# The order of scores, score units and value blocks inside a key tile of an attention loop

## What was changed

Only the order of TensorE's pieces in the loop's tiles changes. In a tile with three units it was score, unit, score, unit, score, score, block, unit and becomes score, score, unit, score, unit, score, block, unit. In a tile with two units it was score, score, unit, score, block, score, unit and becomes score, score, score, unit, block, score, unit. The pieces, their buffers and the orders of the other engines stay.

```diff
             if kind != "loop":
                 return "ssssV"
-            return "sMsMssVM" if j in (0, 2, 3, 5, 7, 8, 10, 12) else "ssMsVsM"
+            return "ssMsMsVM" if j in (0, 2, 3, 5, 7, 8, 10, 12) else "sssMVsM"
```

## The computation

```python
# T = 2048 tokens of 256, S = 1601 context rows of 256, 16 heads of 16; two layers, each:
scores = jnp.einsum('bhqd,bhkd->bhqk', q, k) / jnp.sqrt(jnp.float32(dh))   # q, k with rope in layer 0
attn = jax.nn.softmax(scores, axis=-1)
x = jnp.einsum('bhqk,bhkd->bhqd', attn, v)
...
x = x + attention(layernorm(x), ctx)
x = x + mixture_of_experts(layernorm(x))    # 8 experts, 2 chosen per token
```

## Baseline

| what | value |
|---|---|
| median of three runs | 2271.65 us (2265.66 to 2272.48) |
| the profiled execution, its own time | 2274.39 us |
| its span in the trace | 2272.6 us |
| TensorE matmul busy | 1909.4 us, 84% |
| VectorE busy | 1600.2 us, 70% |
| ScalarE busy | 1189.5 us, 52% |
| chain that ended last, by engine | PE 55%, DVE 17%, issue 16%, POOL 6%, ACT 4% |
| granted TensorE clock from 420 to 800 us | 1.00 |

### One profiled run, no edit

One profiled execution on the slowest core, in us unless ns is written; L12 is line 12 of the kernel. 1 busy time (PEld: TensorE's weight loads), 2 busy tenths in 40 slices (PEclk: granted clock), 3 DMA queues, 4 the chain that ended last, 5 costly groups with the idle time before them and its releaser, 6 DMA issues.

```text
span 2272.6 us, 37602 instructions
## 1 busy us (share of the span) xinstructions
PE 1909.4 (84%) x13100; PEld 1149.2 (51%) x13100; DVE 1600.2 (70%) x2300; ACT 1189.5 (52%) x2211; POOL 448.2 (20%) x399
## 2 busy tenths in 40 slices
PE   7568798989898879998889898888888699888880
PEld 3244333333333268886543333333333699788880
DVE  8477688788888055556878878888861665788882
ACT  4204577777777922222057777777777211344440
POOL 0420000000000005542200000000000204355545
PEclk9757899999999979998579999999999799999995
DMA  6695100000000080000300000000002205111113
GB/s 167 198 137 68 28 16 8 16 8 15 8 15 1 6 110 19 28 0 7 97 8 16 8 15 8 15 8 15 8 2 97 73 8 180 33 45 46 46 37 115
DMA packets 68953, 98.79 MB, mean 43 GB/s; under 512 B 10138, under 2 KB 47906, under 8 KB 68706
## 3 DMA queue, kind: packets, MB, share of 16 engines
q1 hardware_dynamic: 65762, 88.74, 16.7%
q0 software_dynamic: 3072, 8.39, 1.1%
HBM read 66.74 MB, written 33.31 MB: 44 GB/s over the span
## 4 chain that ended last, share of the span: by engine, by line
PE 55%; DVE 17%; issue 16%; POOL 6%; ACT 4%; DMA 2%; SPq 0%; DVEq 0%; POOLq 0%; ACTq 0%
PE ps L691 17%; PE ps L727 12%; PE ps L665 9%; DVE MXC L1450 8%; PE ps L827 4%; PE ps L828 4%; PE ps L829 4%; DVE VHH L1687 3%; ACT PR L1030 3%; POOL HL L1294 3%; DVE M L1489 2%; PE ps L680 2%; PE ps L656 2%; DMA KSTK<-k_parts 1%; POOL YG L1343 1%
## 5 line engine op out<-in xcount | busy, mean ns | idle before, releaser
L1030 ACT ACTIVATE PR<-ps 128x512 f32<-128x512 f32 (+1 forms) x1664 | 877.4, 614 | 302.4 <-PE ps L727 302.1
L1450 DVE TENSOR_REDUCE MXC<-ps 128x2 f32<-128x800 f32 (+1 forms) x896 | 842.9, 988 | 152.4 <-PE ps L665 149.5
L665 PE MATMUL ps<-KSTK,QST 62*128 62x400 f32 (+1 forms) x1792 | 404.2, 409 | 113.0 <-DVE MXC L1450 112.9
L727 PE MATMUL ps<-QST,KSTK 64*128 64x512 f32 (+1 forms) x1664 | 472.4, 420 | 14.3 <-issue 7.3
L691 PE MATMUL ps<-PR,VG 128*32 128x512 f32 (+1 forms) x3328 | 451.6, 615 | 15.0 <-ACT PR L1030 9.8
L665 PEld LDWEIGHTS ps<-KSTK,QST 62*128 62x128 f32 x1792 | 194.2, 187 | 402.3 <-DVE MXC L1450 354.3
L727 PEld LDWEIGHTS ps<-QST,KSTK 64*128 64x128 f32 (+1 forms) x1664 | 222.2, 184 | 197.1 <-ACT PR L1030 166.0
L1231 POOL COPY VG<-V 128x768 f32 (+1 forms) x64 | 32.0, 529 | 850.2 <-PE ps L691 850.2
L827 PE MATMUL ps<-VXH,VWH 128*128 128x256 f32 x624 | 177.7, 285 | 9.3 <-DVE VHF L1682 5.1
L828 PE MATMUL ps<-VXL,VWH 128*128 128x256 f32 x624 | 178.3, 286 | 0.0
L829 PE MATMUL ps<-VXH,VWL 128*128 128x256 f32 x624 | 177.8, 285 | 0.0
(11 more groups left out here) (188 smaller groups left out, 2603.9 us busy)
## 6 DMA issues: line engine op xcount, KB each, us to landing
QST<-q_parts SPq DMA_DIRECT2D x192, 64.0 KB
RES<-in_w SPq DMA_DIRECT2D x24, 512.0 KB, 10.1
q_parts<-PARTS SPq DMA_DIRECT2D x16, 512.0 KB, 3.6
k_parts<-PARTS SPq DMA_DIRECT2D x16, 401.0 KB, 3.4
x_by_slot<-in_zeros SPq DMA_DIRECT2D x1, 5888.0 KB, 91.4
XROWS<-x_by_slot SPq DMA_DIRECT2D x23, 256.0 KB, 2.7
y_by_slot<-YROWS SPq DMA_DIRECT2D x23, 256.0 KB, 2.1
KSTK<-k_parts SPq DMA_DIRECT2D x6, 800.5 KB
```

What stands on the lines that cost most here:

```text
L665: last = nc.tensor.matmul(ps[:, bank + odd_head, 0:w], QST[row:row + NROWS, kq * (HG // 2) + h, 128 * qt:128 * qt + 128], KSTK[row:row + N ...
L727: nc.tensor.matmul(ps[0:KROWS[j], score_bank(tail, c), :], KSTK[row:row + NROWS + 2, head, 128 * j:128 * j + KROWS[j]], QST[row:row + NROW ...
L1030: nc.scalar.activation(PR[p_slot(u, j, h // 2)][0:rows, h % 2, :], ps[0:rows, score_bank(tail, HG * j + h), :], ACT.Exp, scale=DH ** -0.5) ...
L1450: nc.vector.reduce_max(MXC[:, :, pair, ch], ps[:, bank:bank + 2, 0:MAXCOLS[ch][1]], AX.X).then_inc(row_taken, 1)
```

## Expected

The prediction took a cycle through TensorE and VectorE to bound the loop, about 36.5 us per iteration and 1,020 us over 28. The change summed to 0 us, giving 2271 us, with a range from 2250 to 2294 us.

## Timing with the edit

The kernel needs nearly the same time, 0.42% less.

The kernel took 2264.32 us (median of 20 runs, 2254.14 to 2272.78) against 2273.61 us before in the same comparison (20 runs). The ratio is 0.9958, 95% interval 0.9945 to 0.9972: 0.42% faster, 9.5 us. The profiled execution took 2265.69 us, with a span of 2263.9 us.

The account below looks back on a forecast made before the run.

Parts of the forecast that it names:

- the sum: Whole loop: blocks and the units closing each cycle stay where they are, so the change sums to 0 us, giving 2271 us.
- The way to faster: ScalarE gets its work more evenly and late exponentials hold fewer blocks; little to win, chance of faster 0.25.
- The ordinary tiles: Loop tiles: TensorE-VectorE cycle sets 5.41 us per two- and three-unit pair, 3.16 us per three-unit tile alone; moving scores shortens nothing.
- The way to slower: Score ahead of the waiting unit needs a later exponential; 0.15 us slip in 140 tile pairs, 21 us, 2292 us; chance 0.27.

## Afterwards

### Why the prediction was half right

The prediction held all 13 tiles of an iteration for ordinary and the new order for neutral in them, summed the change to 0 us, gave "same" its largest chance and 2271 us as the time. The kernel came out 0.42% faster, at 2264.32 us against 2273.61 us. The gain lies in two tiles that the sum didn't price by themselves: in one the new order fills a wait for VectorE, in the other it evens out the two halves of TensorE's array. That the time fell inside the range of 2250 to 2294 us is owed to the range's width, not to the sum. The way to faster that was named, more even work for ScalarE, isn't the one that came: in the eleven ordinary tiles, whose scores are fed to ScalarE in the new order too, nothing was won.

**The ordinary tiles: right.** The step was that a cycle through TensorE and VectorE sets their length, 5.41 us for a tile with two units and one with three together and 3.16 us for a tile with three alone, and that moving a score into TensorE's stall shortens nothing, since what is left behind the stalled unit takes as long. After the change these lengths were 5.41 and 3.15 us. With the new order in the eleven other tiles alone the kernel took 2277.73 us against 2272.82 us, a ratio of 1.0016 (0.9996 to 1.0036), although TensorE's wait for VectorE ahead of the units fell from 112.9 us to 26.1 us.

**The way to slower: right to be only a rival.** It was that the score now ahead of the waiting unit needs a later exponential and could hold up the unit, for 2292 us. The score did wait for ScalarE (0.47 us in the first line below, a weight load), but the unit behind it waited longer for VectorE (0.40 us more). Timeline after:

```profile
603.25 0.18 PEld L727 LDWEIGHTS ps<-QST,KSTK 64*128 64x128 f32 x1 [0.47 <-ACT PR L1030]
...
603.83 0.19 PEld L665 LDWEIGHTS ps<-KSTK,QST 62*128 62x128 f32 x2 [0.40 <-DVE MXC L1450]
```

**The sum: wrong, by the tiles that it took for ordinary.** An iteration was priced as five tile pairs and three single tiles of a steady stretch, about 36.5 us; before the change it measured 37.83 us in odd and 38.10 us in even iterations. What an order does in the tiles that differ was put at nothing with the rest. Two of these hold the whole gain. With the new order in those two tiles alone the kernel took 2260.17 us against 2272.82 us, a ratio of 0.9948 (0.9927 to 0.9968).

- In tile 1 VectorE is late, because at the end of an iteration it also reduces the units' maxima to row maxima. The prediction said of the two-unit tiles that the third score and the unit only change places, and that the later unit costs VectorE nothing. That was right of VectorE, but here TensorE stood still at that unit: 0.44 us for a unit of 0.18 to 0.22. The new order puts the third score ahead of it, into that wait. Block to block the tile fell from 2.29 to 2.05 us, in every second iteration from 2.53 to 2.30. With the old order and the row maxima left out, together with VectorE's wait ahead of them, it fell to 2.05 us as well, in both: TensorE's wait for a late VectorE was the cause. After the change 0.25 us of it is left in every second iteration.
- In tile 3 the first unit is the spread of reciprocals, which takes the whole array. Even heads use one half of the array's rows and odd heads the other. A lone score ahead of the spread left one half idle, and behind it the odd half still had three matmuls to do (score, unit, score): one turn ahead of the spread and three behind it. With two scores ahead, one in each half, it is one and two. The tile fell from 3.47 to 3.24 us. With one score ahead and the others rearranged behind, pair first, it went back to 3.47 us: three turns behind the spread again.

Together that is 0.23 us in each of two tiles of 28 iterations, some 13 us by the traces. The measured 9.5 us (6.4 to 12.5) is less; by the estimate below TensorE's granted clock accounts for the rest. It differs from execution to execution between its two levels, and the time with it: the profile of the full change (0.917, span 2263.9 us) and that of the change in two tiles alone (0.924, span 2250.7 us) have iterations of equal length, to 0.02 us, and spans 13.2 us apart. The 20 runs of the full change had 0.918 in the mean, 18 runs of the kernel before 0.921. At 0.922 to 0.924 the full change took 2254.14 to 2259.99 us (six runs) and the kernel before 2267.33 to 2272.54 us (four runs). A straight line through time against granted clock, with one slope for both kernels, puts them 13.2 us apart at equal clock, an estimate from these 38 runs. Whether the new order itself lowers the clock isn't shown.

### What to carry to other kernels

Price a change of order by each kind of step that a loop has, not by its steady stretch: list the steps with an extra piece (a reduction at the turn of the loop, an operation on the whole array) and read each from the trace. A wait filled with other work is time won only where that work no longer stands in the path behind the wait; a smaller wait and a higher busy share show nothing by themselves. Where the array is split in halves, count between two pieces that take the whole array the turns of the fuller half, and put work ahead of such a piece where a half would stand idle. Where the granted clock differs between runs, compare times at equal clock.

### What the runs showed of the hardware that was not expected

The halves of the array run past each other. In tile 3 after the change the program has, behind the spread of reciprocals, score, unit (two matmuls, one in each half), score. In the trace one matmul of the unit starts with the first score (630.39 us), and the other (630.72 us) after the second score has started (630.68 us), though it stands ahead of it in the program. The Trainium skill, "TensorE: Matmul & The Clock Gate", section "Part 3: Packing small matmuls — row/col tiling", says that matmuls keep the program's order in their starts and ends; these starts differ from that by 0.04 us, and the measurement decides (ends are modelled in the profile and say nothing here). The Trainium skill, "TensorEngine Tiling (Array Packing)", section "Tiling Modes", says that tiles of the array work independently and in parallel; this trace agrees, with two scores ahead of the spread, one in each half, in the 0.32 us of one.

Closing most of a wait can be worth nothing: with the new order in the eleven ordinary tiles alone, 112.9 us of TensorE's wait for VectorE ahead of the units became 26.1 us, and the time was the same within 0.4%.
